# Stage 5 of a gated cross-attention kernel: two pairs of chunks half an iteration apart

**Profile.** How to read it: one execution, slowest core, us unless ns; L and a number is a source line. 1 busy time by engine, 2 the same in 40 slices (tenths; PEclk the granted TensorE clock), 3 DMA queues, 4 the chain that set the end, 5 groups by cost and what they waited for, 6 DMA issues and landing times.

```text
span 3064.6 us, 41126 instructions
## 1 busy us (share of the span) xinstructions
PE 2204.6 (72%) x13719; PEld 1388.5 (45%) x13719; DVE 1780.3 (58%) x4656; ACT 1294.0 (42%) x2533; POOL 1069.2 (35%) x1152
## 2 busy tenths in 40 slices
PE   3569888888745884888888886666677776315994
PEld 2447545444443563444444443444444434313662
DVE  4775577777622444454545557777778786321344
ACT  2556445444432332556565653222344444312441
POOL 8842123223266664010101001222232332574553
PEclk9779999999857997999999997777899998557997
DMA  6329000000011113000000008970000001112335
GB/s 195 124 67 195 18 10 11 17 10 10 3 36 43 39 41 97 1 1 15 1 14 1 1 1 140 195 118 1 14 8 15 8 15 46 41 52 61 83 81 191
DMA packets 213973, 154.50 MB, mean 50 GB/s; under 512 B 31524, under 2 KB 189929, under 8 KB 213764
## 3 DMA queue, kind: packets, MB, share of 16 engines
q1 hardware_dynamic: 182134, 103.74, 16.7%
q0 software_dynamic: 15456, 35.36, 3.5%
q10 hardware_dynamic: 16176, 12.77, 1.3%
HBM read 66.14 MB, written 86.45 MB: 50 GB/s over the span
## 4 chain that ended last, share of the span: by engine, by line
PE 41%; DVE 25%; POOL 11%; ACT 9%; issue 7%; DMA 5%; ACTq 1%; SPq 1%; POOLq 0%; DVEq 0%
PE ps L2250 4%; DVE arena L1098 4%; POOL disp L2206 4%; DVE arena L1091 3%; ACT arena L357 3%; PE ps L1520 3%; PE ps L1521 3%; DVE arena L958 3%; POOL arena L1075 2%; PE ps L1989 2%; PE ps L2270 2%; PE ps L1498 2%; PE ps L792 2%; PE ps L1509 2%; PE ps L785 2%
## 5 line engine op out<-in xcount | busy, mean ns | idle before, releaser
L357 ACT ACTIVATE arena<-x_res,shift,rs 128x128 f32<-128x128 f32 x512 | 201.6, 484 | 189.3 <-DVE shift L350 139.9
L1098 DVE TENSOR_REDUCE arena<-arena 128x8 f32<-128x512 f32 x256 | 162.7, 676 | 93.5 <-ACT arena L1050 73.6
L339 POOL TENSOR_SCALAR rs<-mv 128x8 f32<-128x8 f32 x32 | 7.7, 240 | 595.5 <-DVE mv L307 568.6
L1075 POOL TENSOR_TENSOR arena<-arena 128x512 f32<-128x512 f32 x64 | 90.8, 1419 | 331.9 <-DVE arena L1101 331.9
L370 PE MATMUL ps<-cst,arena 128*128 128x128 f32 x448 | 83.9, 346 | 141.8 <-ACT arena L357 110.3
L2059 POOL TENSOR_TENSOR arena<-arena 128x256 f32<-128x256 f32 x128 | 82.1, 661 | 257.6 <-DVE arena L1101 257.6
L2213 POOL DMA_INDIRECT ydst<-arena x136 | 132.0, 971 | 109.1 <-DVE arena L2432 86.8
L965 PE MATMUL ps<-arena 128*32 128x64 f32 x4096 | 110.5, 235 | 74.2 <-POOL arena L2059 69.8
L2206 POOL DMA_INDIRECT disp<-arena x128 | 125.1, 977 | 76.6 <-issue 38.7
L2441 DVE TENSOR_TENSOR arena<-ps,arena 128x512 f32<-128x512 f32 x68 | 47.0, 691 | 180.2 <-ACT arena L2327 180.2
L984 PE MATMUL ps<-arena 128*128 128x512 f32 x256 | 143.1, 642 | 10.3 <-DVE arena L1091 10.3
(11 more groups left out here) (357 smaller groups left out, 6142.1 us busy)
## 6 DMA issues: line engine op xcount, KB each, us to landing
disp<-blank SPq DMA_DIRECT2D x6, 8450.0 KB, 89.3
arena<-disp SPq DMA_DIRECT2D x204, 65.0 KB, 1.8
arena<-ctxT SPq DMA_DIRECT2D x48, 256.0 KB
arena<-ydst SPq DMA_DIRECT2D x32, 256.0 KB, 5.1
arena<-in_upw POOLq DMA_DIRECT2D x9, 512.0 KB, 4.4
arena<-in_dnw POOLq DMA_DIRECT2D x9, 512.0 KB, 4.0
x_res<-in_x SPq DMA_DIRECT2D x16, 256.0 KB, 7.3
arena<-in_ctx SPq DMA_DIRECT2D x16, 256.0 KB, 5.9
```

The costliest lines, as they stand in the source:

```text
L357: last = act.activation((into or tile_of)(fl, u, t), fl.xs(i, u)[:, t * 128:(t + 1) * 128], ACT.Identity, bias=shift[:, u, t:t + 1], scale ...
L1075: eng.tensor_tensor(p3, p3, reciprocals(u, b).unsqueeze(2).to_broadcast([128, HP, S]), ALU.mult)\
L1098: dve.tensor_reduce(sums(u, b), prob[u][buf].rearrange("p (h k) -> p h k", h=HP), AX, ALU.add).then_inc(bs["sum"], 1)
```

**Timings so far.**

| | before |
|---|---|
| median of 3 runs | 3063.89 us (3060.59 to 3066.07) |
| the profiled execution: its time, its span | 3066.38 us, 3064.6 us |
| TensorE busy over the span | 2204.6 us (72%) |
| VectorE busy | 1780.3 us (58%) |
| ScalarE busy | 1294.0 us (42%) |
| GpSimd busy | 1069.2 us (35%) |
| stage 5, four stretches from 1222 to 1866 us: TensorE busy in each | 137.09, 137.37, 136.44, 134.37 us |
| the same: ScalarE busy | 94.77, 96.38, 95.30, 89.16 us |

**Reference program.**

```python
x = x + tanh(g_xattn[0]) * _L0_xattn_ref(ctx, ctx, _layernorm(x), ...)        # stage 1
x = x + tanh(g_ffn[0]) * _L0_ffn_ref(_layernorm(x), ...)                      # stage 2
...
x = x + tanh(g_xattn[2]) * _L2_xattn_ref(_layernorm(x), ctx, ...)             # stage 5
...
def _L2_xattn_ref(slots, P, Wq, Wk, Wv, gru_wih, gru_whh, gru_bih, gru_bhh, slot_norm_w, input_norm_w):
    def rmsnorm(x, w, eps=1e-6):
        return x * rsqrt(mean(x * x, axis=-1, keepdims=True) + eps) * w
    def gru_cell(x, h, wih, whh, bih, bhh):
        xr, xz, xn = split(x @ wih.T + bih, 3)
        hr, hz, hn = split(h @ whh.T + bhh, 3)
        r, z = sigmoid(xr + hr), sigmoid(xz + hz)
        n = tanh(xn + r * hn)
        return (1.0 - z) * n + z * h
    Pn = rmsnorm(P, input_norm_w)
    k_proj, v_proj = Pn @ Wk.T, Pn @ Wv.T
    for _ in range(3):
        q_proj = rmsnorm(slots, slot_norm_w) @ Wq.T
        scores = einsum('bkd,bmd->bkm', q_proj, k_proj) * 128 ** -0.5
        attn = softmax(scores, axis=-2)
        attn = attn / (sum(attn, axis=-1, keepdims=True) + 1e-6)
        slots = gru_cell(einsum('bkm,bmd->bkd', attn, v_proj), slots, ...)
    return slots
```

**Modification.**

- Stage 1 also takes, per token, the sum of the squared mean and the variance of the context (VectorE), and raises it to the power -0.5 for all chunks at the stage's end (ScalarE): `rsc`.
- Two weight products are made once ahead of stage 2: the query weights times the key weights, and the value weights times the input weights of the cell. Stage 5 no longer makes a query or a value product; scores come from keys and the state itself.
- The norm of the state and that of the context multiply the scores (`scale2`, 128 x 256 per chunk, partly on GpSimd), in place of the query. The values are the context's tokens times `rsc` (GpSimd), read from DRAM beside `ctxT`.
- Pairs `A` and `Z` run half an iteration apart: in each half step one pair scores while the other does attention products and the cell. The order in every engine's list follows `both_pairs`.
- The state is updated as n + z (h - n) in place of z h + (1 - z) n, with one sigmoid less per chunk and iteration.

```diff
 def l0x_dve(dve):
+    def context_stats(i):
+        for u in U4:
+            dve.wait_ge(ldc[u], 16 * i + 16)
+            for t in range(NT):
+                last = dve.bn_stats(cstats[:, u, t, :], ctok[u][:, t * 128:(t + 1) * 128])
+            last.then_inc(s0["cst"], 1)
+        for u in U4:
+            dve.wait_ge(s0["cst"], V4(i, u))
+            for t in range(NT):
+                last = dve.bn_aggr(cmv[:, u, t, :], cstats[:, u, t, :])
+            last.then_inc(s0["cms"], 1)
+        dve.wait_ge(s0["cms"], 6 * i + 4)
+        dve.tensor_tensor(csquare[:], cmv[:, :, :, 0], cmv[:, :, :, 0], ALU.mult).then_inc(s0["cms"], 1)
+        dve.wait_ge(s0["cms"], 6 * i + 5)
+        dve.tensor_tensor(rsc[:, 4 * i:4 * i + 4, :], csquare[:], cmv[:, :, :, 1], ALU.add).then_inc(s0["cms"], 1)
     ...
     for i in range(0, STEPS4):
+        context_stats(i)
 def l0f_prep_pe(pe):
+    for k in range(3):
+        last = pe.transpose(P[1][1][:, 128 * k:128 * k + 128], w2[:, k, :], eye)
     ...
+    pe.matmul(P[1][2][:, 0:128], turned2[:, 128:256], turned2[:, 0:128], start=True, stop=True)
+    pe.matmul(rows(P[1][3][:, 0:384], 3), turned2[:, 256:384], wih[:], start=True, stop=True).then_inc(W["turned"], 1)
 # stage 5
+def both_pairs(s):
+    def half(pair, k):
+        return pair, k // (2 * ITERS), k % (2 * ITERS) // 2
+    first, second = (A, Z) if s % 2 == 0 else (Z, A)
+    scoring = half(first, s if first is A else s - 1)
+    update = half(second, s if second is A else s - 1) if 0 < s <= HALF_STEPS else None
+    return scoring, update
 def l2x_pe(pe):
+    for s in range(HALF_STEPS + 2):
+        (x, i, it), update = both_pairs(s)
+        if update:
+            y, j, jt = update
+            attend(j, jt, y)
+        if it == 0:
+            if i:
+                slots_out(i - 1, x)
+            if i < STEPS4:
+                keys(i, x)
+                ln_turn(pe, s4, i, four, us=x)
+        if update and it == 0:
+            gates(j, jt, y[0])
+        if i < STEPS4:
+            scores(i, it, x)
+            mean_squares(i, it, x)
+        if update:
+            if it:
+                gates(j, jt, y[0])
+            gates(j, jt, y[1])
+            candidate(j, jt, y)
 def l2x_pool(pool):
+    for u in x:
+        pool.wait_ge(b4["rs"], n)
+        pool.tensor_tensor(part, part, rsc[:, 4 * i + u, :].unsqueeze(2).to_broadcast([128, NT, S]), ALU.mult)\
+            .then_inc(b4["scale"], 1)
     ...
 def l2x_act(act):
+    elif scoring:
+        log_den(j, jt, y[0])
+        square(i, it, x[0])
+        exp_den(j, jt, y[0])
+        square(i, it, x[1])
+        log_den(j, jt, y[1])
+        log_square(i, it, x[0])
+        exp_den(j, jt, y[1])
+        log_square(i, it, x[1])
     ...
+    for u in x:
+        act.wait_ge(b4["sub"], after_it(i, it, u))
+        act.activation(sc2[u], sc2[u], ACT.Exp).then_inc(b4["ex"], 1)
     ...
+    for u in y:
+        act.wait_ge(b4["r"], after_it(j, jt, u))
+        act.activation(rg[u], PA[u][:], ACT.Sigmoid, bias=fcol("br")).then_inc(b4["rg"], 1)
+    for u in y:
+        act.wait_ge(b4["z"], after_it(j, jt, u))
+        act.activation(zg[u], PB[u][:], ACT.Sigmoid, bias=fcol("bz")).then_inc(b4["keep"], 1)
     ...
+    for u in y:
+        act.wait_ge(b4["t2"], after_it(j, jt, u))
+        act.activation(hn[u], rg[u], ACT.Tanh, bias=c_("bih2")).then_inc(b4["n"], 1)
+    act.preload_act_table_set(LN_EXP)
 def l2x_dve(dve):
+    for u in x:
+        dve.wait_ge(b4["scale"], n)
+        dve.wait_ge(b4["sc"], n)
+        dve.tensor_tensor(sc2[u], PA[u][:, 0:256], scale2[u], ALU.mult).then_inc(b4["qs"], 1)
     ...
+    for u in y:
+        dve.wait_ge(b4["n"], after_it(j, jt, u))
+        dve.tensor_tensor(rg[u], slots[u], hn[u], ALU.subtract).then_inc(b4["state"], 1)
+    for u in y:
+        dve.tensor_tensor(rg[u], rg[u], zg[u], ALU.mult).then_inc(b4["gru"], 1)
+    for u in y:
+        dve.tensor_tensor(slots[u], hn[u], rg[u], ALU.add).then_inc(b4["new"], 1)
```

More of the change, by code:

```diff
@@ L253, in build @@
         shift = sb("shift", [128, 4, NT])
+        cstats = sb("cstats", [128, 4, NT, 6])
+        cmv = sb("cmv", [128, 4, NT, 2])
+        csquare = sb("csquare", [128, 4, NT])
+        rsc = sb("rsc", [128, NCH, NT])
         F_TGB = {}
@@ L677, in l0x_act @@
                     ln_norm(act, s0, i + 1, four)
+            act.wait_ge(s0["cms"], 6 * STEPS4)
+            act.activation(rsc[:], rsc[:], ACT.Ln, bias=eps(1)).then_inc(s0["cms"], 1)
+            act.wait_ge(s0["cms"], 6 * STEPS4 + 1)
+            act.activation(rsc[:], rsc[:], ACT.Exp, scale=-0.5).then_inc(s0["cms"], 1)
             for u in U4:
@@ L755, in l0f_prep_pe @@
             pe.matmul(rows(P[0][2][:], 4), ones, rowc[:, 0:4, :], start=True, stop=True)
+            for k in range(3):
+                last = pe.transpose(P[1][1][:, 128 * k:128 * k + 128], w2[:, k, :], eye)
+            last.then_inc(W["turned"], 1)
             pe.wait_ge(W["column"], 2)
             pe.matmul(rows(P[0][3][:, 0:256], 2), ones, rowc[:, 4:6, :], start=True, stop=True).then_inc(W["turned"], 1)
+            pe.wait_ge(W["column"], 3)
+            pe.matmul(P[1][2][:, 0:128], turned2[:, 128:256], turned2[:, 0:128], start=True, stop=True)
+            pe.matmul(rows(P[1][3][:, 0:384], 3), turned2[:, 256:384], wih[:], start=True, stop=True).then_inc(W["turned"], 1)
         def l0f_prep_dve(dve):
@@ L766, in l0f_prep_dve @@
             dve.tensor_scalar(rowc[:, 5, :], eye, fcol("bo1"), None, ALU.mult).then_inc(W["column"], 1)
-            dve.wait_ge(W["turned"], 3)
+            dve.wait_ge(W["turned"], 4)
+            dve.tensor_copy(turned2, P[1][1][:, 0:384]).then_inc(W["column"], 1)
             dve.tensor_copy(rowc[:, 0:4, :], rows(P[0][2][:], 4))
-            dve.tensor_copy(rowc[:, 4:6, :], rows(P[0][3][:, 0:256], 2)).then_inc(W["folded"], 1)
+            dve.tensor_copy(rowc[:, 4:6, :], rows(P[0][3][:, 0:256], 2))
+            dve.wait_ge(W["turned"], 5)
+            dve.tensor_copy(w2[:, 1, :], P[1][2][:, 0:128])
+            dve.tensor_copy(wih[:], rows(P[1][3][:, 0:384], 3)).then_inc(W["folded"], 1)
         def l0f_pe(pe):
@@ L1199, in l1f_sp @@
             after(sp, s2)
+            for u in U4:
+                load_context(sp, 0, u)
             sp.dma_start(late1, a["const"][:, at["late1"][0]:at["late1"][1]]).then_inc(s3["late"], 16)
@@ L1445, in build @@
         v2 = [z[u].take(CH) for u in U4]
-        q2 = [z[u].take(CH) for u in U4]
+        sq2 = [z[u].take(CH) for u in U4]
         sc2 = [z[u].take(CH // 2) for u in U4]
+        scale2 = [z[u].take(CH // 2) for u in U4]
         atb = [z[u].take(NT * 128).rearrange("p (t h n) -> p t h n", t=NT, h=2) for u in U4]
@@ L1454, in build, with load_context @@
         hn = [z[u].take(CH) for u in U4]
-        keep = q2
+        ctx2 = four.rest
+        HALF_STEPS = 2 * ITERS * STEPS4
+        def load_context(sp, i, u):
+            sp.dma_start(cT4[u], ctxT[4 * i + u]).then_inc(ld4[u], 16)
+            sp.dma_start(rows(ctx2[u], NT), ctx_v[4 * i + u]).then_inc(ld4[u], 16)
         def l2x_sp(sp):
             after(sp, s3)
-            ctx_sp(sp, ld4, four, lambda i, u: sp.wait_ge(s4["pn"], V4(i, u)))
+            for i in range(1, STEPS4):
+                for u in U4:
+                    sp.wait_ge(s4["k"], V4(i - 1, u))
+                    sp.wait_ge(s4["v2"], V4(i - 1, u))
+                    load_context(sp, i, u)
@@ L1461, in after_it @@
         def after_it(i, it, u):
             return 4 * (ITERS * i + it) + u + 1
+        def both_pairs(s):
[5 more added lines that the diff above has]
+            return scoring, update
         def l2x_pe(pe):
             after(pe, s3)
[L1467 to L1478, removed]
-                    for t in range(NT):
[L1480 to L1528, removed]
@@ new lines, in attend @@
+            def attend(i, it, us):
+                for u in us:
+                    n = after_it(i, it, u)
+                    pe.wait_ge(b4["at"], n)
+                    pe.matmul(PB[u][:], ones, atb[u].rearrange("p t h n -> p (t h n)"), start=True, stop=True).then_inc(b4["den"], 1)
+                    if it == 0:
+                        pe.wait_ge(s4["v2"], V4(i, u))
+                    for t in range(NT):
+                        last = pe.matmul(PA[u][:, t * 128:(t + 1) * 128], v2[u][:, t * 128:(t + 1) * 128],
+                                         atb[u][:, t, :, :], start=True, stop=True)
+                    last.then_inc(b4["up"], 1)
@@ L1529, in l2x_pe, with slots_out @@
+            def slots_out(i, us):
+                for u in us:
                     pe.wait_ge(b4["new"], after_it(i, ITERS - 1, u))
@@ L1532, in l2x_pe, with keys, scores @@
                     last.then_inc(s4["out"], 1)
+            def keys(i, us):
+                for u in us:
+                    pe.wait_ge(ld4[u], PAST4[u] + 32 * i + 32)
+                    pe.matmul(PB[u][:], w2[:, 1, :], cT4[u], start=True, stop=True).then_inc(s4["k"], 1)
```

(226 more changed lines are left out.)

68 lines of the change are left out of this document (4 added, 64 removed), and 2 rows, old and new, of the table past7.

**Effect.** New time over old: 0.9518, so faster.

The changed kernel takes 2915.66 us (median; 2912.33 to 2921.09), against 3064.43 us before: a ratio of 0.9518, with a 95% interval of 0.95 to 0.9535, or 149 us less.

What follows compares the result with a forecast made beforehand. TensorE was taken to bound stage 5: 24 half iterations at 20.5 us plus 20 us for the ends give 512 us, 132 less than now. With 6 us added, 3064 - 132 + 6 = 2938 us, range 2895 to 2995.

Steps and rivals of the forecast that it cites:

- the nearest limit of stage 5: Stage 5 before: TensorE claimed busy 137 of 161 us per group of four chunks, VectorE 86 and ScalarE 96.
- the other engines fit beside it: Stage 5 after: VectorE and ScalarE claimed at about 14 us each of a half iteration, ScalarE with two table loads.
- The half iteration: Stage 5 after: claimed 20.5 us for each of 24, of which 18.1 us are TensorE products.
- the rest lost mostly where a pair changes its chunk: Stage 5 after: waits beyond 18.1 us of products, mostly at chunk changes, bring a half iteration to 20.5 us.
- the tail of one pair's update: Stage 5 after: claimed to run under the other pair's attention products; no size of its own given.
- four groups of 161 us: Stage 5 before: its time taken as four groups of four chunks, 644 us.
- 132 us was predicted for the stage: Stage 5: claimed to shorten by 132 us, from 644 to 512 us.
- The 6 us to be added ahead of stage 5: Ahead of stage 5: context statistics and weight products together claimed to add 6 us.
- The context statistics in stage 1: Stage 1: 6.9 us of VectorE per step of four chunks, mostly in its idle time while tokens are turned.
- The way in which it could have ended slower: Stage 5: in-order ScalarE and VectorE queues make pairs wait, 27 us per half iteration, about 3118 us total; slower 0.04.

**Why the prediction was right, and where its terms were off.**

The main cause of the measured outcome: pairs that run half an iteration apart let TensorE work through one pair's softmax and state update with the other pair's products, and with TensorE's list setting the pace, the products taken off it shorten the time one for one. With all the new work but all four chunks in step, the kernel took 3007.45 us, 55 less than the kernel before beside it (3062.96 us); the offset on top of that gives the other 92 us, down to 2915.66 (149 less than 3064.43). With the offset but the dropped products put back it took 2988.20 us, so taking off 69 us of products gives 73 us once the pairs are offset. That kernel is still 75 us below the one before. The 55 and the 75 are not two parts of a sum: both hold the narrower norm products, the early load of the context and the single sigmoid. What the offset gives without any of these was not measured.

- That TensorE is the nearest limit of stage 5 was right. Putting 69 us of products back cost 73 us, while putting the second sigmoid back, 33 us of ScalarE, cost about 5 us.
- That the other engines fit beside it was right, but only just. With the second sigmoid per chunk and iteration put back a regular half step took 17.47 us in place of 17.16 and its chain of waits went through ScalarE; by this ScalarE has some 0.85 us of room per half step (an estimate). The prediction gave it 14 us of 20.5; in regular half steps it is busy for up to 15.1 of 17.2.
- The half iteration was predicted at 20.5 us, 18.1 of them products, with the rest lost mostly where a pair changes its chunk. Measured: 481.92 us from the first attention product to the end, over 24 half iterations, is 20.08 us; 17.2 us where no pair changes chunk (TensorE busy for 16.5) and 24.3 to 27.1 us where one does. The size and the place of the loss were right. TensorE's busy time, 434.54 us or 18.1 per half iteration, matches in part by luck: the norm product was taken at 0.86 us and takes 0.53, and time at the lower clock, which the prediction didn't count, works the other way.
- That the tail of one pair's update runs under the other pair's attention products was right: the chain of waits leaves TensorE for 4.1 us per regular half step, and TensorE has 2 x (0.86 + 0.89) = 3.5 us of those products to do in it.
- The term that was mis-sized is stage 5 before. I took four groups of 161 us, 644 us, and left out the stage's first 18.9 us: the stage takes 660.2 us from its first instruction to its last. So 132 us was predicted for the stage and 157 measured; 16 of the 25 us lie in this number and 9 in stage 5 after (503.1 us against 512).
- The 6 us to be added ahead of stage 5 were 5.5 us in the two profiles, in part by luck. The context statistics in stage 1 cost nothing, for the reason given: the stage's last two writes to the residual start at 203.75 us after the change and at 203.86 before, and VectorE's idle time for ScalarE's work there fell from 41.7 to 21.0 us. Some 2.7 us went into the weight products ahead of stage 2: the start of its last write to the residual moved from 340.6 to 343.3 us. A delay that the prediction left out came in stage 4, where the loads of the first context stood ahead of the stage's constants: VectorE waited 9.85 us for them, 2.40 before. With the constants first it waited 2.55 us, stage 5 began 6.6 us earlier and the kernel took 2906.98 us. Part of that delay is hidden by the stage's own length, from its first cast to its end 371.0 us against 375.0 before; it scatters from 368.6 to 378.4 us between profiles of the same code.
- The way in which it could have ended slower, 27 us per half iteration from lists that make the pairs wait for each other, is what happens in the half steps with a change of chunk, 24.3 to 27.1 us, but in those alone.

**What to carry to other kernels.**

Where independent chains pass through the same steps together, the busiest engine idles at every step that isn't its own; running two halves of them half a round apart fills this. In this kernel work on that engine's list then paid in full, 73 us for 69, where in step it paid in part, 2.8 us of 4.8 in an iteration. Look how far behind the next engine is before taking more off: here it is under 1 us per half step, so the next cut on TensorE alone can't be expected to pay like this one. Count a stage from its first instruction to its last before you take a share of it, and price the rounds at which a chain begins anew by themselves. Look at what a load that is moved earlier now stands in front of.

**What was not expected of the hardware.**

- Less work for TensorE is worth less than its length when the chunks run in step: with some 69 us of products gone and 16 us taken off by narrower norms, the kernel with all chunks in step won only 55 us, and TensorE's wait for the softmax grew from 43.0 to 89.9 us. The granted clock from the first attention product on was 0.88 there, 0.93 before: a record of the first product after such a wait lasts up to 1.22 us, against 0.592 us as a rule.
- Stage 5 began at 1208.1, 1208.7, 1210.2 and 1218.4 us in the profiles of four kernels whose stages 1 to 4 are the same. From VectorE's first cast in stage 4 to the stage's end it is 368.6, 371.0, 371.3 and 378.4 us, so most of the scatter arises in stage 4. Nothing here shows why; it is more than the 5.5 us discussed above, and only the wait for the constants, read in the same place in each trace, is firm.
